# A sparse-feature evaluator: features in front, the head packed onto 128 partitions, the first transfers cut anew

## Chip, cores and metric

One core of a Trainium2 chip. The metric is the time of one execution in microseconds (us), the median of several. A profiled execution gives a trace: times in it count from the first instruction (the span), and its own time is somewhat longer than the span.

## What is computed

Two 0/1 matrices, `w_in` and `b_in`, of 1024 rows and 5128 features each go through one wide layer and three small ones:

```
w = w_in @ W_ft + b_ft                    # 5128 -> 128
b = b_in @ W_ft + b_ft
l0 = us * [w, b] + them * [b, w]          # us, them: 1024 x 1; l0: 1024 x 256
l0 = clip(l0, 0, 1)
l1 = clip(l0 @ W1 + b1, 0, 1)             # 256 -> 32
l2 = clip(l1 @ W2 + b2, 0, 1)             # 32 -> 32
y = l2 @ Wo + bo                          # 32 -> 1
```

All of it is float32. The two inputs are 42 MB, `W_ft` is 2.6 MB.

## The kernel before

**Tiles and groups.** 5120 features are 40 tiles of 128; the last 8 features and the bias `b_ft` form a small matmul of their own with 9 rows (L251, `add_rem`). The rows form four groups of 256. A group has 512 columns (256 rows of both inputs) and one PSUM bank, `ft`. Groups 0 to 2 are run whole (`FULL = 3`); the last is split into two halves of 128 rows (256 columns), the first half's 40 tiles ahead of the second's ("half-tiles").

**Stages.** The x data pass through a ring of five slots in SBUF (`x_ring`), each of 8 tiles (2 MB). SyncE issues the transfers: at the start a piece of the weights (L165) and a slot of x (L166) by turns, five of each; then a slot again as soon as VectorE has converted all of it (`converted`) and ScalarE has checked it (`checked`), L170. The last group comes in 13 pieces that shrink from 2 MB to 128 KB (`PIECES`, L176).

- ScalarE sums the low halves of each x value (L215, `sum_low`). Values that are exactly 0 or 1 give zero, and then x is exact in the matmul's reduced format. Otherwise a slower path behind `redo` runs everything again; it is not entered with these inputs.
- VectorE converts x in units of 1024 columns (2 tiles, or 4 half-tiles; L352, `convert`) into one of five buffers `x_unit`, and splits the weights, four tiles at a time, into a high and a low part (L342 to L346).
- TensorE (PE) does two matmuls for each tile, one with the high and one with the low weights (L244, L245, `multiply`).

**The head of a group** is woven into the next group's work. VectorE mixes the sums with `us` and `them` in four steps (L367 to L376, `mix`), PE does three layers (L257 to L266, `head_step`), and VectorE clips between them (L381, L386) and copies the result (L391). The layers have 32 outputs, so the head's tiles are 32 partitions by 256 (or 128) columns; layers 2 and 3 take their biases as one more row of the weights, and that row meets a row of ones in `l1` and `l2`. `us` and `them` are spread over the 128 partitions by eight passes on PE (L280) and copied by ScalarE (L225).

**Order.** It is written out by hand for each engine. In the last group `HEAD_AT` says after which unit of each half PE does the three head steps, `MIX_AFTER` and `CLIP_AFTER` after which converted unit VectorE mixes, clips and copies. Both engines run in order, so a wait of one holds up all its later work.

Of the kernel before, what the change touches and what calls it, by code (L numbers as in the profile page):

```python
# [23 lines left out]
P = 128  # L24
# [3 lines left out]
GR = 256  # L28
# [41 lines left out]
CHECKS = FULL * SLOTS + len(PIECES)  # L70


# [3 lines left out]
B1_AT = WO_AT + 1  # L76
WR_AT = B1_AT + L2
SMALL = WR_AT + L1


def build(nc, x_main, x_last, x_rem, w_main, small, sides, out):
    with ExitStack() as ctx:
# [13 lines left out]
        xr_sb = sb("xr_sb", [REM + 1, GROUPS * GC])  # L96
        small_sb = sb("small_sb", [P, SMALL])
        low_sums = sb("low_sums", [P, CHECKS])
# [4 lines left out]
        redo = sb("redo", [1, 1], I32)  # L103
        ut = sb("ut", [P, 2, ROWS])
        by_them = sb("by_them", [P, GC])
        mixed = sb("mixed", [P, GC])
        l0 = sb("l0", [P, 2, GR])
        l1 = sb("l1", [P, GR])
        l2 = sb("l2", [P, GR])
        y_sb = sb("y_sb", [1, ROWS])  # L110

        ft = ctx.enter_context(nc.psum_tensor("ft", [P, GROUPS, GC], F32))
        bc = ctx.enter_context(nc.psum_tensor("bc", [P, 4, 512], F32))
        by_us = bc[:, 3, :]
# [3 lines left out]
        w2 = small_sb[:, W2_AT:W2_AT + L3]  # L118
        wo = small_sb[:, WO_AT:WO_AT + 1]
        b1 = small_sb[0:1, B1_AT:B1_AT + L2]  # L120
        w_rem = small_sb[0:REM + 1, WR_AT:WR_AT + L1]

        x_landed = [sem(f"x_landed{c}") for c in range(SLOTS)]
        piece_landed = [sem(f"piece_landed{k}") for k in range(len(PIECES))]
        w_landed = [sem(f"w_landed{c}") for c in range(SLOTS)]
# [8 lines left out]
        ones_set = sem("ones_set")  # L134
        ut_spread = sem("ut_spread")
        ut_copied = sem("ut_copied")
# [14 lines left out]
        again_done = sem("again_done")  # L151

        def half_bank(h):
            return ft[:, (FULL + h) % GROUPS, 0:HC]
# [4 lines left out]
        def _(sp):  # L159
            def slot_free(r, c):  # L160
                sp.wait_ge(converted, UNITS * (r - 1) + SLOT_UNITS * (c + 1))
                sp.wait_ge(checked, SLOTS * (r - 1) + c + 1)
# [41 lines left out]

        @block.scalar
        def _(act):
            act.dma_start(ut[0:1, :, :], sides).then_inc(sides_landed, 16)
            act.dma_start(small_sb[:, :], small).then_inc(small_landed, 16)
            act.wait_ge(ones_set, 1)
            act.dma_start(xr_sb[0:REM, :], x_rem).then_inc(rem_landed, 16)  # L210
# [6 lines left out]
            for c in range(SLOTS):  # L217
                act.wait_ge(x_landed[c], 16)
                if c >= 2:
                    act.wait_ge(checked, c - 1)  # L220
                sum_low(c % 2, T * GC * c, T * GC * (c + 1), low_sums[:, c:c + 1])
                if c == 1:
                    for h in range(4):
                        act.wait_ge(ut_spread, h + 1)
                        nc.scalar.copy(ut[:, h // 2, 512 * (h % 2):512 * (h % 2) + 512],  # L225
                                       bc[:, h]).then_inc(ut_copied, 1)
            with act.Fori(1, FULL) as r:
                for c in range(SLOTS):
                    act.wait_ge(x_landed[c], 16 * (r + 1))
                    act.wait_ge(checked, SLOTS * r + max(c - 1, 0))  # L230
                    sum_low(c % 2, T * GC * c, T * GC * (c + 1), low_sums[:, bass.ds(SLOTS * r + c, 1)])
            for k, (a, b) in enumerate(PIECES):
                i = SLOTS * FULL + k
                act.wait_ge(piece_landed[k], 16)
                act.wait_ge(checked, i - min(k, 1))
                sum_low(k % 2, HC * a, HC * b, low_sums[:, i:i + 1])

        @block.tensor
        def _(pe):
            def multiply(bank, n, buf, w0, tiles, cols, start, stop):  # L240
                x = x_unit[:, buf, 0:tiles * cols].rearrange("p (t n) -> p t n", t=tiles)
                pe.wait_ge(converted, n + 1)
                for t in range(tiles):
                    nc.tensor.matmul(bank, w_high[:, w0 + t], x[:, t], start=start and t == 0, stop=False)  # L244
# [4 lines left out]
            def add_rem(bank, col, n, stop=False):  # L249

                return nc.tensor.matmul(bank, w_rem, xr_sb[:, bass.ds(col, n)], start=False, stop=stop)  # L251

            def head_step(i, s, n):

                if i == 0:
                    sums = bc[0:L2, 0, 0:n]
                    nc.tensor.matmul(sums, b1, ones_row[:, 0:n], start=True, stop=False)  # L257
                    pe.wait_ge(l0_ready, s + 1)
                    nc.tensor.matmul(sums, w1[0], l0[:, 0, 0:n], start=False, stop=False)  # L259
                    nc.tensor.matmul(sums, w1[1], l0[:, 1, 0:n], start=False, stop=True).then_inc(h1_done, 1)  # L260
                if i == 1:
                    pe.wait_ge(l1_ready, s + 1)
                    nc.tensor.matmul(bc[0:L3, 1, 0:n], w2, l1[:, 0:n], start=True, stop=True).then_inc(h2_done, 1)  # L263
                if i == 2:
                    pe.wait_ge(l2_ready, s + 1)
                    nc.tensor.matmul(bc[0:1, 2, 0:n], wo, l2[:, 0:n], start=True, stop=True).then_inc(hy_done, 1)  # L266

            def slot(r, c):
                for u in range(SLOT_UNITS * c, SLOT_UNITS * (c + 1)):
                    multiply(ft[:, r], UNITS * r + u, u % BUFFERS, UT * u, UT, GC, u == 0, u == UNITS - 1)  # L270

            for u in range(UNITS):
                if u % (WT // UT) == 0:
                    pe.wait_ge(w_split, 2 * (u // (WT // UT)) + 2)
                multiply(ft[:, 0], u, u % BUFFERS, UT * u, UT, GC, u == 0, u == UNITS - 1)
                if u == SLOT_UNITS - 1:
                    pe.wait_ge(ones_set, 2)
                    pe.wait_ge(sides_landed, 16)
                    for h in range(4):
                        nc.tensor.matmul(bc[:, h], ones_row[:, 0:P],  # L280
                                         ut[0:1, h // 2, 512 * (h % 2):512 * (h % 2) + 512],
                                         start=True, stop=True).then_inc(ut_spread, 1)
                if u == 2 * SLOT_UNITS - 1:
                    pe.wait_ge(rem_landed, 16)
                    pe.wait_ge(small_landed, 16)
                    add_rem(ft[:, 0], 0, GC)
            pe.wait_ge(ut_copied, 4)
            pe.wait_ge(ones_set, 6)
            with pe.Fori(1, FULL) as r:
                for c in range(SLOTS):  # L290
                    slot(r, c)
                    if c == 0:
                        add_rem(ft[:, r], r * GC, GC)
                    if 1 <= c < 4:
                        head_step(c - 1, r - 1, GR)

            for j, (a, b, _) in enumerate(HALF_UNITS):
                h = a // TILES
                i = j - h * FIRST_HALF
                multiply(half_bank(h), UNITS * FULL + j, j % BUFFERS, a - h * TILES, b - a, HC,  # L300
                         a % TILES == 0, b % TILES == 0)
                if i == 1:
                    add_rem(half_bank(h), FULL * GC + h * HC, HC)
                if i in HEAD_AT[h]:
                    head_step(HEAD_AT[h].index(i), FULL - 1 + h, (GR, HR)[h])
            last = STREAMS - 1
            head_step(0, last, HR)
            pe.wait_ge(low_maxed, 1)
            nc.tensor.matmul(low_total, low_max[:, :], ones_col[:, :], start=True, stop=True).then_inc(low_totalled, 1)
            head_step(1, last, HR)  # L310
            head_step(2, last, HR)

            pe.wait_ge(redo_known, 1)
            with pe.If(pe.value_load(redo[:, :], min_val=0, max_val=1) != 0):
                with pe.Fori(0, GROUPS) as g:
                    for c in range(SLOTS):
                        pe.wait_ge(again_landed[c], 32 * (g + 1))
                        for t in range(T):
                            mm = nc.tensor.matmul(ft[:, g], w_sb[:, T * c + t], x_full[:, c, t],
                                                  start=c == 0 and t == 0, stop=False)  # L320
                        mm.then_inc(again_used[c], 1)
                    add_rem(ft[:, g], g * GC, GC, stop=True).then_inc(again_done, 1)
                    for i in range(3):
                        head_step(i, g + STREAMS, GR)

        @block.vector
        def _(dve):
            nc.vector.memset(xr_sb[:, :], 1.0).then_inc(ones_set, 1)
            nc.vector.memset(ones_row[:, :], 1.0).then_inc(ones_set, 1)  # L329
            nc.vector.memset(l1[L2:2 * L2], 1.0).then_inc(ones_set, 1)  # L330
            nc.vector.memset(l1[2 * L2:], 1.0).then_inc(ones_set, 1)
            nc.vector.memset(l2[L3:2 * L3], 1.0).then_inc(ones_set, 1)
            nc.vector.memset(l2[2 * L3:], 1.0).then_inc(ones_set, 1)
            nc.vector.memset(ones_col[:, :], 1.0).then_inc(ones_set, 1)

            def split_weights(i):
# [4 lines left out]
                dve.wait_ge(w_landed[WT * i // T], 16)  # L341
# [37 lines left out]
            def clip_l1(s, n):  # L379
                dve.wait_ge(h1_done, s + 1)  # L380
                nc.vector.tensor_scalar(l1[0:L2, 0:n], bc[0:L2, 0, 0:n], 0.0, 1.0, ALU.max,  # L381
# [118 lines left out]
```

## Time and profile before

| | us |
|---|---|
| median of 3 runs (126.93 to 127.41) | 126.97 |
| the profiled execution | 127.24 |
| its span | 125.5 |
| PE busy | 105.6 (84%) |
| VectorE busy | 81.3 (65%) |
| ScalarE busy | 78.9 (63%) |
| GpSimd busy | 0.2 |
| transfers: 44.87 MB, mean rate over the span | 358 GB/s |

A busy share is an average over stages that have different limits; what sets the end is read from the chain of waits and from the last stage. Matmuls overlap in PE's pipeline, so the durations of neighbouring ones add up to more than the time that they take; the spacing of their starts, or the pieces of the chain, give that.

### The profile page before, as it was taken

How to read it: one execution, taken by the hardware profiler on the slowest of the kernel's cores; microseconds unless marked ns; L12 is line 12 of the kernel's file. 1: busy time of each engine (PE TensorE's matmuls, PEld its weight loads, DVE VectorE, ACT ScalarE, POOL GpSimd, SP SyncE). 2: the span in 40 equal slices, each digit the busy share in tenths (PEclk: the TensorE clock that was granted, in tenths of full speed). 3: DMA queues.
4: the chain of work that ended last, by engine and by line, in shares of the span. 5: the costliest groups of instructions: out<-in, count | busy, mean ns of one | idle time of the engine just before them, and what ended most of it. 6: DMA issues, size and time to landing. Idle time of an engine off the chain costs nothing.

```text
span 125.5 us, 1443 instructions
## 1 busy us (share of the span) xinstructions
PE 105.6 (84%) x470; PEld 73.5 (59%) x470; DVE 81.3 (65%) x158; ACT 78.9 (63%) x61; POOL 0.2 (0%) x4
## 2 busy tenths in 40 slices
PE   0004999999998889999896999999889999999941
PEld 0003752676885746576575574775579677777920
DVE  6806969498986937538448676466398266935561
ACT  0406469856475938569678687696696999950000
POOL 0000000000000000000000000000000000000000
PEclk9999995589999999999999999999999999999995
DMA  3999999999999999999999999999999999700000
GB/s 94 447 402 360 434 418 419 422 415 421 434 428 434 436 428 413 418 423 444 423 434 434 428 423 418 428 439 423 434 407 410 428 407 407 253 5 5 0 0 9
DMA packets 4923, 44.87 MB, mean 358 GB/s; under 512 B 554, under 2 KB 938, under 8 KB 2347
## 3 DMA queue, kind: packets, MB, share of 16 engines
q1 hardware_dynamic: 4754, 44.57, 85.4%
q10 hardware_dynamic: 162, 0.21, 0.5%
q8 instruction: 4, 0.07, 0.2%
q14 instruction: 3, 0.02, 0.1%
HBM read 44.77 MB, written 0.00 MB: 357 GB/s over the span
## 4 chain that ended last, share of the span: by engine, by line
DMA 62%; PE 23%; issue 6%; DVE 6%; ACT 0%; SPq 0%; ACTq 0%; DVEq 0%
DMA x_ring<-x_main 45%; DMA x_ring<-x_last 16%; PE ft L244 10%; PE ft L245 8%; DVE x_unit L352 3%; PE bc L266 1%; PE bc L263 1%; PE bc L259 1%; PE bc L260 1%; PE bc L257 1%; PE ft L251 0%; DVE w_low L346 0%; ACT low_copy L215 0%; DVE mixed L372 0%; DVE bc L367 0%
## 5 line engine op out<-in xcount | busy, mean ns | idle before, releaser
L215 ACT ACTIVATE low_copy<-x_ring 128x4096 uint8<-128x4096 uint16 (+7 forms) x28 | 73.9, 2639 | 29.0 <-DMA x_ring<-x_main 26.7
L244 PE MATMUL ft<-x_unit,w_high 128*128 128x512 f32 (+1 forms) x200 | 72.3, 376 | 15.5 <-DVE x_unit L352 15.5
L352 DVE CAST x_unit<-x_ring 128x1024 fp32r<-128x1024 f32 (+3 forms) x84 | 52.3, 658 | 28.1 <-DMA x_ring<-x_main 22.8
L245 PE MATMUL ft<-x_unit,w_low 128*128 128x512 f32 (+1 forms) x200 | 68.7, 358 | 0.0
L244 PEld LDWEIGHTS ft<-x_unit,w_high 128*128 128x128 f32 x200 | 39.1, 196 | 33.0 <-issue 15.6
L245 PEld LDWEIGHTS ft<-x_unit,w_low 128*128 128x128 f32 x200 | 39.3, 197 | 4.7
L346 DVE TENSOR_TENSOR w_low<-w_sb,w_cut 128x512 fp32r<-128x512 f32 x10 | 6.8, 684 | 0.0
L215 ACT ACTIVATION_READ_ACCUMULATOR low_copy<-x_ring 128x1 f32 (+1 forms) x28 | 5.2, 187 | 0.0
L381 DVE TENSOR_SCALAR l<-bc 32x256 f32<-32x256 f32 (+1 forms) x5 | 1.8, 357 | 5.2 <-PE bc L260 5.2
L280 PE MATMUL bc<-ut,ones_row 1*128 1x512 f32 x8 | 5.1, 798 | 0.0
L251 PE MATMUL ft<-xr_sb,small_sb 9*128 (+2 forms) x10 | 4.8, 554 | 0.0
L345 DVE CAST w_high<-w_cut 128x512 fp32r<-128x512 f32 x10 | 4.3, 427 | 0.3
L342 DVE TENSOR_SCALAR w_cut<-w_sb 128x512 uint32<-128x512 uint32 x10 | 4.2, 419 | 0.0
L367 DVE TENSOR_TENSOR bc<-ft,ut 128x512 f32 (+2 forms) x5 | 2.9, 585 | 1.5 <-PE ft L245 1.5
L259 PE MATMUL bc<-l,small_sb 128*32 128x256 f32 (+1 forms) x10 | 2.7, 348 | 1.3 <-DVE l L376 1.3
L386 DVE TENSOR_SCALAR l<-bc 32x256 f32<-32x256 f32 (+1 forms) x5 | 1.8, 356 | 2.7 <-PE bc L263 2.7
L215 ACT ACT_TABLE_LOAD x1 | 1.3, 1283 | 3.3 <-DVE ones_row L329 3.3
L391 DVE COPY y_sb<-bc 1x256 f32 (+2 forms) x5 | 1.8, 356 | 2.4 <-PE bc L266 2.4
L263 PE MATMUL bc<-l,small_sb 128*32 128x256 f32 (+1 forms) x10 | 2.8, 361 | 0.3 <-DVE l L381 0.3
L266 PE MATMUL bc<-l,small_sb 128*1 128x256 f32 (+1 forms) x10 | 2.7, 359 | 0.4 <-DVE l L386 0.4
L280 PEld LDWEIGHTS bc<-ut,ones_row 1*128 1x128 f32 x8 | 1.7, 221 | 2.2 <-issue 2.2
L372 DVE TENSOR_TENSOR mixed<-bc,by_them 128x512 f32<-128x512 f32 (+1 forms) x5 | 2.9, 580 | 0.1
(26 smaller groups left out, 21.3 us busy)
## 6 DMA issues: line engine op xcount, KB each, us to landing
x_ring<-x_main SPq DMA_DIRECT2D x15, 2048.0 KB, 21.8
x_ring<-x_last SPq DMA_DIRECT2D x2, 2048.0 KB, 20.5
x_ring<-x_last SPq DMA_DIRECT2D x3, 1024.0 KB, 18.2
w_sb<-w_main SPq DMA_DIRECT2D x5, 512.0 KB, 15.3
x_ring<-x_last SPq DMA_DIRECT2D x1, 768.0 KB, 19.7
x_ring<-x_last SPq DMA_DIRECT2D x1, 640.0 KB, 16.8
x_ring<-x_last SPq DMA_DIRECT2D x1, 512.0 KB, 17.7
x_ring<-x_last SPq DMA_DIRECT2D x2, 256.0 KB, 18.5
```

Of the source, the lines that this page charges most:

```text
L215: nc.scalar.activation(low_copy[:, buf, 0:b - a], low, ACT.Copy, accum_out=place).then_inc(checked, 1)
L244: nc.tensor.matmul(bank, w_high[:, w0 + t], x[:, t], start=start and t == 0, stop=False)
L245: mm = nc.tensor.matmul(bank, w_low[:, w0 + t], x[:, t], start=False, stop=stop and t == tiles - 1)
L251: return nc.tensor.matmul(bank, w_rem, xr_sb[:, bass.ds(col, n)], start=False, stop=stop)
L259: nc.tensor.matmul(sums, w1[0], l0[:, 0, 0:n], start=False, stop=False)
L263: nc.tensor.matmul(bc[0:L3, 1, 0:n], w2, l1[:, 0:n], start=True, stop=True).then_inc(h2_done, 1)
L266: nc.tensor.matmul(bc[0:1, 2, 0:n], wo, l2[:, 0:n], start=True, stop=True).then_inc(hy_done, 1)
L280: nc.tensor.matmul(bc[:, h], ones_row[:, 0:P], ut[0:1, h // 2, 512 * (h % 2):512 * (h % 2) + 512], start=True, stop=True).then_inc(ut_spre ...
L342: nc.vector.tensor_scalar(w_cut[:, i % 2].bitcast(U32), w.bitcast(U32), HIGH_BITS, None, ALU.bitwise_and).then_inc(w_masked, 1)
L345: nc.vector.tensor_copy(high, w_cut[:, i % 2]).then_inc(w_split, 1)
L346: nc.vector.tensor_tensor(low, w, w_cut[:, i % 2], ALU.subtract).then_inc(w_split, 1)
L352: nc.vector.tensor_copy(x_unit[:, buf, 0:b - a], x_ring[:, a:b]).then_inc(converted, 1)
```

## The change

- The last features and `b_ft` open each sum instead of joining it later: `begin_sums`, five matmuls before any other, with `x_rem` brought in by four transfers, one group for each 32 partitions. The two halves of the last group get a bank each.
- `us` and `them` are spread by one GpSimd instruction (`partition_broadcast`); PE's eight passes and ScalarE's four copies go.
- The head is packed: the rows of a group are dealt to four blocks of 32 partitions (`Q = 4`), so the tiles are 128 partitions by 64 (or 32) columns. Layer 0 becomes eight matmuls into four blocks, layers 1 and 2 one matmul each with block-diagonal weights that GpSimd builds (`w2_sb`, `wo_sb`). Biases come as matmuls of one row (`add_bias`), ahead of each layer.
- The first slot of x comes in two parts of 4 tiles; the weights in two transfers, tiles 0 to 7 first, then 8 to 39.
- In the last group the mix of group 2 is done in one go after unit 3 (it was one step after each of units 1 to 4), and the first half's head steps come one unit earlier.

```diff
-HEAD_AT = ((5, 7, 9), (3, 5, 7))
-MIX_AFTER = ({1: (0,), 2: (1,), 3: (2,), 4: (3,)}, {1: (0, 1, 2, 3)})
-CLIP_AFTER = ((6, 8, 9), (4, 6, 8))
+HEAD_AT = ((4, 6, 8), (3, 5, 7))
+MIX_AFTER = (3, 1)
+CLIP_AFTER = ((6, 8), (4, 6, 8))
+Q = P // L2
+FIRST_CUTS = (0, 4, 8, 16, 24, 32, 40)
+W_CUTS = (0, 8, 40)
...
-            for c in range(SLOTS):
-                sp.dma_start(w_sb[:, T * c:T * c + T], w_main[:, T * c:T * c + T]).then_inc(w_landed[c], 16)
-                sp.dma_start(x_full[:, c], x_main[0, :, T * c:T * c + T]).then_inc(x_landed[c], 16)
+            for k, (a, b) in enumerate(FIRST):
+                if k < len(W_FIRST):
+                    c, d = W_FIRST[k]
+                    sp.dma_start(w_sb[:, c:d], w_main[:, c:d]).then_inc(w_landed[k], 16)
+                sp.dma_start(x_ring[:, GC * a:GC * b],
+                             x_main[0, :, a:b].rearrange("p t n -> p (t n)")).then_inc(first_landed[k], 16)
...
+        @block.gpsimd
+        def _(pool):
+            nc.gpsimd.memset(w2_sb[:, :], 0.0).then_inc(blocks_cleared, 1)
+            nc.gpsimd.memset(wo_sb[:, :], 0.0).then_inc(blocks_cleared, 1)
+            pool.wait_ge(blocks_cleared, 2)
+            pool.wait_ge(small_landed, 16)
+            for q in range(Q):
...
+            pool.wait_ge(sides_landed, 16)
+            nc.gpsimd.partition_broadcast(ut[:, :, :].rearrange("p k n -> p (k n)"), sides_sb[:, :]).then_inc(ut_spread, 1)
...
+            for g in range(GROUPS):
+                act.dma_start(xr_sb[32 * g:32 * g + REM, :], x_rem[:, GC * g:GC * g + GC]).then_inc(rem_landed, 16)
+            act.dma_start(sides_sb[:, :], sides).then_inc(sides_landed, 16)
+            act.dma_start(bias_sb[:, :], biases).then_inc(biases_landed, 16)
...
+            def begin_sums(bank, g, a=0, b=GC):
+                rows = slice(32 * g, 32 * g + REM + 1)
+                nc.tensor.matmul(bank, small_sb[rows, WR_AT:WR_AT + L1], xr_sb[rows, a:b], start=True, stop=False)
+            def add_bias(i, n):
+                nc.tensor.matmul(head_sums(i, n), head_bias[i], ones_row[:, 0:n // Q], start=True, stop=False)
+            def layer(i, s, n):
...
+                    for q in range(Q):
+                        for side in range(2):
+                            x = l0[:, side, 0:n].rearrange("p (h q r) -> p h q r", q=Q, r=HR // Q)[:, :, q]
+                            mm = nc.tensor.matmul(sums[L2 * q:L2 * q + L2], w1[side], x, start=False, stop=side == 1)
...
+            pe.wait_ge(small_landed, 16)
+            pe.wait_ge(rem_landed, 16 * GROUPS)
+            for g in range(FULL):
+                begin_sums(ft[:, g], g)
+            for h in range(2):
+                begin_sums(half_bank(h), FULL, HC * h, HC * h + HC)
...
+            pe.wait_ge(y_ready, last)
+            for i in range(3):
+                add_bias(i, HR)
+            layer(0, last, HR)
```

## Rows read from the trace of the kernel before

**Rows 1.** The page, 40 slices of 3.1 us: what the DMAs moved.
```profile
GB/s 94 447 402 360 434 418 419 422 415 421 434 428 434 436 428 413 418 423 444 423 434 434 428 423 418 428 439 423 434 407 410 428 407 407 253 5 5 0 0 9
```

**Rows 2.** Timeline of ScalarE: start, duration in us, instruction, idle time before it.
```profile
90.54 3.62 ACT L215 ACTIVATE low_copy<-x_ring 128x4096 uint8<-128x4096 uint16 x1 [1.08 <-DMA x_ring<-x_last]
...
95.44 3.62 ACT L215 ACTIVATE low_copy<-x_ring 128x4096 uint8<-128x4096 uint16 x1 [1.19 <-DMA x_ring<-x_last]
```

**Rows 3.** Timeline, all engines, from the last big matmul on.
```profile
119.04 0.43 DVE L367 TENSOR_TENSOR bc<-ft,ut 128x256 f32<-128x256 f32 x1 [1.48 <-PE ft L245]
...
120.64 0.14 PEld L259 LDWEIGHTS bc<-l,small_sb 128*32 128x32 f32 x2 [1.57 <-DVE l L376]
...
121.30 0.28 DVE L381 TENSOR_SCALAR l<-bc 32x128 f32<-32x128 f32 x1 [0.63 <-PE bc L260]
...
121.63 0.14 PEld L263 LDWEIGHTS bc<-l,small_sb 128*32 128x32 f32 x2 [0.45 <-DVE l L381]
...
122.19 0.28 DVE L386 TENSOR_SCALAR l<-bc 32x128 f32<-32x128 f32 x1 [0.55 <-PE bc L263]
122.52 0.09 PEld L266 LDWEIGHTS bc<-l,small_sb 128*1 128x1 f32 x2 [0.75 <-DVE l L386]
...
123.14 0.28 DVE L391 COPY y_sb<-bc 1x128 f32<-1x128 f32 x1 [0.68 <-PE bc L266]
```

**Rows 4.** Timeline of PE, the first matmul of group 2.
```profile
67.02 0.49 PE L244 MATMUL ft<-x_unit,w_high 128*128 128x512 f32 x1 [1.06 <-DVE x_unit L352]
```

**Rows 5.** DMA issues: count, size, us from issue to landing.
```profile
small_sb<-small ACTq DMA_DIRECT2D x1, 128.5 KB, 9.3
```

**Rows 6.** The chain of waits in order of time: start, us, what.
```profile
98.13 0.12 PE ft L244
...
98.36 0.55 PE bc L257 x2
98.91 0.55 PE bc L259 x2
99.46 0.43 PE bc L260 x2
99.89 0.32 PE ft L244
...
102.21 0.55 PE bc L263 x2
...
105.07 0.52 PE bc L266 x2
...
110.92 0.33 PE bc L257 x2
111.25 0.34 PE bc L259 x2
111.58 0.22 PE bc L260 x2
...
113.62 0.34 PE bc L263 x2
...
115.39 0.31 PE bc L266 x2
```

**Rows 7.** Groups of instructions by line and shape: busy us, mean ns; idle before.
```profile
L251 PEld LDWEIGHTS ft<-xr_sb,small_sb 9*128 9x128 f32 x10 | 1.5, 184 | 1.3 <-issue 1.1
...
L381 DVE TENSOR_SCALAR l<-bc 32x256 f32<-32x256 f32 x3 | 1.2, 409 | 2.5 <-PE bc L260 2.5
...
L259 PEld LDWEIGHTS bc<-l,small_sb 128*32 128x32 f32 x10 | 0.7, 108 | 3.0 <-DVE l L376 1.6 <-issue 1.4
```

**Rows 8.** Timeline, 106 to 109 us: the second half's mix and third unit.
```profile
106.57 0.41 DVE L367 TENSOR_TENSOR bc<-ft,ut 128x256 f32<-128x256 f32 x1
...
108.01 1.76 DVE L352 CAST x_unit<-x_ring 128x1024 fp32r<-128x1024 f32 x3
...
108.75 0.39 PE L244 MATMUL ft<-x_unit,w_high 128*128 128x256 f32 x1 [0.22 <-DVE x_unit L352]
```

More of the change, by code:

```diff
@@ L75, with build @@
 WO_AT = W2_AT + L3
-B1_AT = WO_AT + 1
-WR_AT = B1_AT + L2
+WR_AT = WO_AT + 1
 SMALL = WR_AT + L1
-def build(nc, x_main, x_last, x_rem, w_main, small, sides, out):
+FIRST_CUTS = (0, 4, 8, 16, 24, 32, 40)
+FIRST = list(zip(FIRST_CUTS, FIRST_CUTS[1:]))
+W_CUTS = (0, 8, 40)
+W_FIRST = list(zip(W_CUTS, W_CUTS[1:]))
+def build(nc, x_main, x_last, x_rem, w_main, small, biases, sides, out):
     with ExitStack() as ctx:
@@ L239, in _, with multiply @@
         def _(pe):
-            def multiply(bank, n, buf, w0, tiles, cols, start, stop):
+            def multiply(bank, n, buf, w0, tiles, cols, stop):
                 x = x_unit[:, buf, 0:tiles * cols].rearrange("p (t n) -> p t n", t=tiles)
@@ L243, in multiply @@
                 for t in range(tiles):
-                    nc.tensor.matmul(bank, w_high[:, w0 + t], x[:, t], start=start and t == 0, stop=False)
+                    nc.tensor.matmul(bank, w_high[:, w0 + t], x[:, t], start=False, stop=False)
                     mm = nc.tensor.matmul(bank, w_low[:, w0 + t], x[:, t], start=False,
@@ L261, in head_step @@
                 if i == 1:
                     pe.wait_ge(l1_ready, s + 1)
-                    nc.tensor.matmul(bc[0:L3, 1, 0:n], w2, l1[:, 0:n], start=True, stop=True).then_inc(h2_done, 1)
+                    nc.tensor.matmul(sums, w2_sb[:, :], l1[:, 0:m], start=False, stop=True).then_inc(h2_done, 1)
                 if i == 2:
                     pe.wait_ge(l2_ready, s + 1)
[L266 to L270, printed above, removed]
+                    nc.tensor.matmul(sums, wo_sb[:, :], l2[:, 0:m], start=False, stop=True).then_inc(hy_done, 1)
@@ L274, in _ @@
                     pe.wait_ge(w_split, 2 * (u // (WT // UT)) + 2)
[L275 to L288, printed above, removed]
-            with pe.Fori(1, FULL) as r:
[L290 to L295, printed above, removed]
+                multiply(ft[:, 0], u, u % BUFFERS, UT * u, UT, GC, u == UNITS - 1)
@@ L297, in _ @@
+            pe.wait_ge(ones_set, 3)
+            pe.wait_ge(biases_landed, 16)
+            pe.wait_ge(blocks_set, 2 * Q)
+            with pe.Fori(1, FULL) as r:
+                for u in range(UNITS):
+                    multiply(ft[:, r], UNITS * r + u, u % BUFFERS, UT * u, UT, GC, u == UNITS - 1)
+                    if u in (5, 9, 13):
+                        add_bias((u - 5) // 4, GR)
+                        layer((u - 5) // 4, r - 1, GR)
             for j, (a, b, _) in enumerate(HALF_UNITS):
@@ L311, in _ @@
-            head_step(2, last, HR)
+            layer(1, last, HR)
+            layer(2, last, HR)
             pe.wait_ge(redo_known, 1)
             with pe.If(pe.value_load(redo[:, :], min_val=0, max_val=1) != 0):
+                for g in range(GROUPS):
+                    begin_sums(ft[:, g], g)
                 with pe.Fori(0, GROUPS) as g:
@@ L318, in _ @@
                         for t in range(T):
-                            mm = nc.tensor.matmul(ft[:, g], w_sb[:, T * c + t], x_full[:, c, t],
-                                                  start=c == 0 and t == 0, stop=False)
+                            mm = nc.tensor.matmul(ft[:, g], w_sb[:, T * c + t], x_full[:, c, t], start=False,
+                                                  stop=c == SLOTS - 1 and t == T - 1)
                         mm.then_inc(again_used[c], 1)
-                    add_rem(ft[:, g], g * GC, GC, stop=True).then_inc(again_done, 1)
                     for i in range(3):
-                        head_step(i, g + STREAMS, GR)
+                        add_bias(i, GR)
+                        layer(i, g + STREAMS, GR)
         @block.vector
@@ L423, in _ @@
                 convert(UNITS * FULL + j, j % BUFFERS, HC * a, HC * b)
-                if i == 1:
+                if i == MIX_AFTER[h]:
                     dve.wait_ge(unit_used, UNITS * FULL + h * FIRST_HALF)
-                for m in MIX_AFTER[h].get(i, ()):
-                    mix(m, s, bank, row, n)
+                    for m in range(4):
+                        mix(m, s, bank, row, n)
                 if i == CLIP_AFTER[h][0]:
@@ L445, in _ @@
             clip_l2(s, HR)
-            copy_y(s, row, HR)
+            copy_y(s, row // Q, HR)
             dve.wait_ge(redo_known, 1)
@@ L476 @@
         small[:, at:at + L2] = np.asarray(L0_rec_W1)[L1 * k:L1 * k + L1]
-    small[:L2, W2_AT:W2_AT + L3] = np.asarray(L0_rec_W2)
-    small[L2, W2_AT:W2_AT + L3] = np.asarray(L0_rec_b2)
-    small[:L3, WO_AT:WO_AT + 1] = np.asarray(L0_rec_Wo)
-    small[L3, WO_AT:WO_AT + 1] = np.asarray(L0_rec_bo)
-    small[0, B1_AT:B1_AT + L2] = np.asarray(L0_rec_b1)
-    small[:REM, WR_AT:WR_AT + L1] = w_ft[flat:]
-    small[REM, WR_AT:WR_AT + L1] = np.asarray(L0_rec_b_ft)
+    for q in range(Q):
+        small[L2 * q:L2 * q + L2, W2_AT:W2_AT + L3] = np.asarray(L0_rec_W2)
+        small[L3 * q:L3 * q + L3, WO_AT:WO_AT + 1] = np.asarray(L0_rec_Wo)
+    for g in range(GROUPS):
+        small[32 * g:32 * g + REM, WR_AT:WR_AT + L1] = w_ft[flat:]
+        small[32 * g + REM, WR_AT:WR_AT + L1] = np.asarray(L0_rec_b_ft)
+    biases = [np.tile(np.asarray(b).reshape(-1), Q) for b in (L0_rec_b1, L0_rec_b2, L0_rec_bo)]
     arrays = {
@@ L489 @@
         "small": small,
-        "sides": np.stack([np.asarray(r_us), np.asarray(r_them)]).reshape(1, 2, ROWS),
+        "biases": np.concatenate(biases).reshape(1, -1),
+        "sides": np.stack([np.asarray(r_us), np.asarray(r_them)]).reshape(1, 2 * ROWS),
     }
```

143 lines of the change are left out of this document (68 added, 75 removed).

## Prediction

> **What bounds the kernel now.** I read four views in this order: the page's slices, ScalarE's timeline (it starts on a piece of x as soon as it has landed), the chain of waits, and the PE and VectorE timelines of the last 30 us. The slices show 400 to 447 GB/s from the second to the 34th (360 in the fourth) and next to nothing after the 35th of 40 [rows 1]: up to about 109 us the DMA engines are never without work. ScalarE starts on the first piece of the last group at 90.54 and on the second at 95.44, 4.9 us apart for 2 MB [rows 2], so PE's work on that group cannot begin earlier than the bytes allow. From there on the chain leaves the DMAs: PE works until the last mix starts at 119.04, and a serial tail of small steps ends at 123.42 (123.14 + 0.28) [rows 3], with the output's transfer up to 125.5 behind it. So two things set the end: when the second piece lands, and what PE has to do from there on, plus the tail. Work before 90 us counts only if it makes PE or a transfer late. PE is not late there: at the start of group 2 it stands waiting 1.06 us for a cast, which waits for a landing [rows 4].
>
> **First slots and weights.** The bytes are the same. The first x part comes after 1.5 MB instead of 2.6, which buys nothing at the end, since a 2 MB slot is refilled while four others, 20 us of transfers, are queued. Larger weight transfers may run a little better, x in smaller parts a little worse; nothing prices that, so I bound it by 0.3 us either way (a sixteenth of one slot's 4.9) and take -0.1. PE now waits at its start for the small table and the last features. The table took 9.3 us to land [rows 5]; four transfers of features queue behind it, so PE begins at 11 to 13 us, now at 11.2. Five opening matmuls follow, ten passes: 6 x 0.42 + 4 x 0.215 = 3.4 us by the pace of L260, 0.82 ns a column [rows 6], and up to twice that if PE still runs at the lower of its two clock levels. But L280's eight passes of 512 columns, 3.4 us by the same pace, are gone from PE's first group, and so is its L251. PE reaches the end of group 0 within about 2 us of now. Each later group gives back 0.9 us (its L251) beside the 1 us that it waits already, so up to some 4 us of lateness is gone by 90 us. Sum so far: -0.1.
>
> **Sides by GpSimd.** Off the path if done before about 40 us, when VectorE first mixes; the cover is the 25 us from the landing of the sides to there. No row shows a GpSimd operation of this size: from below it costs 0, from above see rival (2). I take 0.
>
> **A pass of the packed layer.** L260's two passes take 0.43 us with 256 columns and 0.22 with 128 [rows 6]: 0.215 and 0.11 each, 0.82 ns a column, almost no fixed part. So 64 columns stream in 0.058 and 32 in 0.031. Two loads of 32-wide weights start 0.03 apart (0.14 for two of 0.108) [rows 3, 7]; with each load exposed it would be 0.088 and 0.061. From above, a pass should not outlast one of 128 columns on the same weights, 0.11. I take 0.065 and 0.045, near the streaming time, since the passes stand back to back.
>
> **The head steps, full size (256 rows).** Now: step 0 is 0.55 + 0.55 + 0.43, steps 1 and 2 are 0.55 and 0.52, and the first matmul after each takes 0.32 instead of 0.12: 1.73 + 0.75 + 0.72 = 3.20 [rows 6]. New: a bias is L257's fixed 0.12 (0.55 - 0.43) plus two short passes, 0.12, plus 0.08 where weights are 128 wide instead of 32 (0.184 against 0.108 a load) [rows 7]: 0.32, and 0.24 for the last. Layer 0 has 4 x 2 matmuls of two passes: 0.12 + 16 x 0.065 = 1.16. Layer 1 is 0.32, layer 2 is 0.24. With 0.2 for each restart: 1.68 + 0.84 + 0.68 = 3.20. No change.
>
> **Half size (128 rows).** Now 0.33 + 0.34 + 0.22 + 0.2 = 1.09, 0.54 and 0.51, together 2.14 [rows 6]. New: bias 0.11 + 0.06 + 0.08 = 0.25, layer 0 0.12 + 16 x 0.045 = 0.84, restart 0.2, so 1.29; step 1 0.25 + 0.25 + 0.2 = 0.70; step 2 0.17 + 0.17 + 0.2 = 0.54; together 2.53. Here the packed form costs 0.4.
>
> **First half of the last group.** The second piece lands at 95.44, and its cast puts unit 4 at about 96.15 in both kernels, so taking L251 out here only lengthens a wait. The mix after i = 3 fits before the landing too: four casts of 0.6 from 90.54 on, then some 2.4 us for four steps on 512 columns (1.44 on 256, rows 8). From unit 4 on, six units of eight matmuls at 0.12 are 5.76. Now three of them restart after a wait (0.6) and the heads are 3.20: 9.56, to 105.7; the chain has 105.59 (105.07 + 0.52) [rows 6]. New: the heads come one unit earlier and VectorE has casts in hand, so one restart is left: 5.76 + 0.2 + 3.20 = 9.16, to 105.3. VectorE has then copied y, which now waits until 105.6.
>
> **The mix of the second half.** This is the largest term. Now VectorE begins it at 106.57, behind the late copy and one more cast, ends at 108.01, casts, and PE starts the third unit at 108.75 [rows 8], with an L251 and a wait before it. New: the mix starts as the last unit of the first half ends, 105.3, takes the same 1.44, and cast and start another 0.74: 107.5. PE's two units in hand (1.9) do not quite cover that. PE is 1.25 us earlier; the same units and 0.4 more of heads follow, so it ends 0.85 earlier, at 118.1. The last pieces, landed by 110, don't stop it.
>
> **The tail** [rows 3]. The mix keeps its four steps; the three biases (0.7) hide in PE's 1.57 us of waiting for it. Layer 0 from start to clip is 0.66 now; four passes of 0.11 out, sixteen of 0.045 in: +0.28. Layer 1 (0.56) loses 2 x 0.08 and gains 0.08: -0.08. Layer 2 (0.62): -0.16. A clip of 256 columns takes 0.41 and of 128 0.28, 1.0 ns a column [rows 3, 7], so of 32 columns 0.18: three times -0.10. Together -0.26. The output has the same 4 KB.
>
> **Sum:** -0.1 - 0.85 - 0.26 = -1.2 us. The profiled execution took 127.24, which gives 126.0; it stands 0.27 above the median of 126.97, which gives 125.8. I forecast 125.9.
>
> **Rivals.** (1) Slower: the short passes of layer 0 take as long as 128-column ones, 0.11, because each waits for its own weights. That is 16 x 0.045 at full size and 32 x 0.065 in the half-size head and the tail, +2.8: 128.7. It decides from about 0.025 us a pass above mine. For it speaks that a load of 32-wide weights lasts 0.108; against it that two of them start 0.03 apart. Chance 0.15.
>
> (2) Slower: GpSimd makes VectorE late. In the first group VectorE splits all weights and casts every unit, in the order in which PE needs them, so a hold-up there makes PE late by as much, and what exceeds the 4 us given back by 90 us reaches the end; with my gain of 1.2 it decides from about 5 us. A hold-up of 6 gives 127.9. Fetching GpSimd's code by the same DMA engines belongs here: what it takes from them delays every landing. The Trainium skill ("SBUF — State Buffer", SBUF: two separate sides) says that a GpSimd instruction and certain VectorE instructions take the ports they share for a whole instruction, while the other stands still; no run here shows the two together. Chance 0.12.
>
> (3) No change: PE finds another wait in the second half, for instance for casts behind clips that now wait for a longer head, and gives back 0.85 of the 1.25. Then PE ends where it does now, and 126.6 is left. For it speaks that VectorE and PE wait for each other by turns throughout that stretch; against it that the late copy is gone. Chance 0.15.
>
> (4) Faster still: the four column groups of layer 0 run side by side. If sixteen passes take the time of eight, 0.5 is saved once and 0.36 twice: 124.7. Nothing in the trace speaks for it, since all its matmuls begin at partition 0. The Trainium skill ("TensorE: Matmul & The Clock Gate", Part 3) says that matmuls whose outputs lie in different groups of 32 partitions can run concurrently, 2.38 times faster for three. Against it here: four passes of one group follow each other before the next group comes. Chance 0.10.
>
> **Numbers.** My own case has 0.48, from 125.2 to 126.5. About 0.5%, 0.63 us, is what a measurement of this kernel can tell from no change: faster means under 126.3, slower over 127.6. Faster: 0.42 of mine, 0.10 of (4), 0.03 of (3), so 0.55. Slower: 0.12 of (1), whose passes may be only half as slow, and 0.08 of (2), so 0.20. The rest, 0.25, is the same. The range 124.7 to 128.1 takes in (3), (4), most of (2) and half the price of (1), and leaves out some 0.15.
>
> **What would show it.** Landings of the last group within 0.4 us of 90.5 and 95.4; no PE wait before the fourth and sixth unit after the second landing; the second half's third unit near 107.5; layer 0 of a half-size head 0.84 us long, its passes 0.045 apart; PE done near 118.1; the small clips 0.18. It goes wrong if landings move by more than 0.5 (weights, code fetches), if layer 0 takes over 1.5 us, or if VectorE shows a gap beside GpSimd's broadcast and PE no longer waits for a landing at 90 us.

## The result, and the profile after

The changed kernel takes **123.62 us** (median of four runs, 123.22 to 123.91), the one before 127.02 on the same chip (126.93 to 127.41). The ratio is 0.9725, 95% interval [0.969, 0.9759]: 2.7% faster, where 125.9 us was forecast with a range from 124.7 to 128.1. The sign was right and the size was not: the gain is some 3.4 us instead of 1.1, and the time lies below the range.

The profiled execution took 123.22 (the lowest of the four) against 127.24, a difference of 4.02 us. I split it at two points that both traces show: ScalarE's start on the second piece of the last group, and the start of the last mix. First ScalarE's timeline of the kernel after, in the columns of [rows 2]; its early rows are wanted further down.

```profile
45.56 3.62 ACT L248 ACTIVATE low_copy<-x_ring 128x4096 uint8<-128x4096 uint16 x1 [1.65 <-DMA x_ring<-x_main]
...
50.47 3.62 ACT L248 ACTIVATE low_copy<-x_ring 128x4096 uint8<-128x4096 uint16 x1 [1.19 <-DMA x_ring<-x_main]
...
89.53 3.62 ACT L248 ACTIVATE low_copy<-x_ring 128x4096 uint8<-128x4096 uint16 x1 [1.09 <-DMA x_ring<-x_last]
...
94.42 3.62 ACT L248 ACTIVATE low_copy<-x_ring 128x4096 uint8<-128x4096 uint16 x1 [1.18 <-DMA x_ring<-x_last]
```

Then the chain of waits of the kernel after, from the second landing on (start, us, what). It answers to [rows 6] and, from 115.96 on, to [rows 3].

```profile
96.39 0.36 PE bc L284 x2
96.75 0.38 PE bc L295 x16
...
99.24 0.36 PE bc L284 x2
99.60 0.36 PE bc L299 x2
...
101.92 0.20 PE bc L284 x2
102.12 0.20 PE bc L302 x2
...
103.52 0.42 DVE by_us L393
...
104.97 0.70 DVE x_unit L378
...
105.72 0.39 PE ft L273
...
107.89 0.33 PE bc L284 x2
108.23 0.28 PE bc L295 x15
...
115.96 0.42 DVE by_us L393
...
117.56 0.43 PE bc L295 x12
...
118.01 0.20 DVE l L407
...
118.25 0.42 PE bc L299 x2
...
118.70 0.20 DVE l L412
...
118.95 0.24 PE bc L302 x2
...
119.21 0.18 DVE y_sb L417
```

L284 is a bias, L295 is layer 0, L299 and L302 are layers 1 and 2. Layer 0 has sixteen passes; where the chain counts 15 or 12, records are missing, and its length still runs from start to end.

| stretch | before | after | change | forecast |
|---|---|---|---|---|
| second landing at | 95.44 | 94.42 | -1.02 | -0.1 |
| from there to the last mix | 23.60 | 21.54 | -2.06 | -0.85 |
| from there to y copied | 4.38 | 3.43 | -0.95 | -0.26 |
| sum | | | -4.03 | -1.21 |

What the reader is to see: layer 0 of a full-size head is 0.38 us long and that of a half-size head 0.28. The forecast had 1.16 and 0.84 for them.

### The profile page after: what moved, and what is told of

It reads as the page before. It is cut to its first block, busy times and chain, and to the rows that moved or that the text cites. A ratio compares the mean times of both kernels' runs of the same rounds, so it can differ in the third digit from the quotient of the medians.

```text
span 121.4 us, 1596 instructions
## 1 busy us (share of the span) xinstructions
PE 94.7 (78%) x542; PEld 71.6 (59%) x542; DVE 77.4 (64%) x154; ACT 77.2 (64%) x59; POOL 4.7 (4%) x15
## 4 chain that ended last, share of the span: by engine, by line
DMA 66%; PE 16%; DVE 7%; issue 7%; SPq 2%; ACT 0%; ACTq 0%; DVEq 0%
DMA x_ring<-x_main 49%; DMA x_ring<-x_last 17%; PE ft L273 7%; PE ft L274 6%; DVE x_unit L378 3%; PE bc L284 1%; PE bc L299 1%; SPq L181 1%; PE bc L295 1%; DVE mixed L398 1%; DVE by_us L393 1%; SPq L180 1%; DVE by_them L395 1%; DVE w_low L372 0%; PE bc L302 0%
## 5 line engine op out<-in xcount | busy, mean ns | idle before, releaser
L274 PE MATMUL ft<-x_unit,w_low 128*128 128x512 f32 (+1 forms) x200 | 67.5, 352 | 0.0
L378 DVE CAST x_unit<-x_ring 128x1024 fp32r<-128x1024 f32 (+3 forms) x84 | 51.0, 662 | 21.0 <-DMA x_ring<-x_main 18.7
L281 PE MATMUL ft<-xr_sb,small_sb 9*128 9x512 f32 (+1 forms) x10 | 2.1, 947 | 10.3 <-DMA xr_sb<-x_rem 10.3
L284 PE MATMUL bc<-ones_row,bias_sb 1*128 1x64 f32 (+3 forms) x30 | 5.2, 260 | 0.0
L284 PEld LDWEIGHTS bc<-ones_row,bias_sb 1*128 1x128 f32 (+1 forms) x30 | 3.3, 148 | 3.1 <-issue 2.1
L407 DVE TENSOR_SCALAR l<-bc 128x64 f32<-128x64 f32 (+1 forms) x5 | 1.1, 212 | 5.6 <-PE bc L295 5.6
L412 DVE TENSOR_SCALAR l<-bc 128x64 f32<-128x64 f32 (+1 forms) x5 | 1.1, 212 | 5.3 <-PE bc L299 5.3
L393 DVE TENSOR_TENSOR by_us<-ft,ut 128x512 f32 (+2 forms) x5 | 2.9, 580 | 1.9 <-PE ft L274 1.9
L398 DVE TENSOR_TENSOR mixed<-by_us,by_them 128x512 f32<-128x512 f32 (+1 forms) x5 | 2.9, 586 | 0.2
L395 DVE TENSOR_TENSOR by_them<-ft,ut 128x512 f32 (+2 forms) x5 | 2.9, 575 | 0.0
L295 PE MATMUL bc<-l,small_sb 128*32 128x64 f32 (+1 forms) x80 | 2.1, 216 | 0.9 <-DVE l L402 0.9
```

Source lines behind the costliest of these rows:

```text
L284: nc.tensor.matmul(head_sums(i, n), head_bias[i], ones_row[:, 0:n // Q], start=True, stop=False)
L295: mm = nc.tensor.matmul(sums[L2 * q:L2 * q + L2], w1[side], x, start=False, stop=side == 1)
L378: nc.vector.tensor_copy(x_unit[:, buf, 0:b - a], x_ring[:, a:b]).then_inc(converted, 1)
L393: nc.vector.tensor_tensor(us, rows(bank), side(0), ALU.mult).then_inc(mix_step, 1)
L395: nc.vector.tensor_tensor(them, rows(bank), side(1), ALU.mult).then_inc(mix_step, 1)
L398: nc.vector.tensor_tensor(rows(mixed[:, 0:2 * n]), us, them[:, :, ::-1], ALU.add).then_inc(mix_step, 1)
```

## The experiments

Runs with the same kernel before are compared with each other; the changed kernel's 123.62 comes from a chip where the kernel before took 127.02, so its ratio is the better yardstick across chips.

**Where the short layer 0 comes from.** My theory after the result: matmuls into different blocks of 32 partitions run side by side, which the forecast had only as rival (4). The rival to it: short passes are simply cheaper than streaming suggests, wherever they write. This kernel lets the eight matmuls of layer 0 all write into the first block of 32 partitions, at four places in the columns. It leaves layer 0's result out of what follows, so its output is not the reference's.

```diff
-mm = nc.tensor.matmul(sums[L2 * q:L2 * q + L2], w1[side], x, start=False, stop=side == 1)
+mm = nc.tensor.matmul(bc[0:L2, 0, 128 + m * q:128 + m * q + m], w1[side], x, start=side == 0, stop=side == 1)
```

> Changed kernel, but layer 0's eight matmuls write to one block of 32 partitions, at four different column places, instead of to four blocks; same count of passes, columns and weights (what layer 0 gives is left out of the result, which only has the biases from there on). If the four column groups of PE work side by side, sixteen passes in one group go at the streaming pace, some 0.06 us at 64 columns and 0.035 to 0.045 at 32: layer 0 takes 0.9 to 1.0 instead of 0.38 at full size and 0.5 to 0.7 instead of 0.28 at half size and in the tail, and the time is 124.4 to 124.9. Rival: a short pass simply costs 0.02 to 0.025, whatever the group: layer 0 stays at 0.4 and 0.3, and the time at 123.6.

It took 124.81 (124.66 to 124.97), ratio 0.9829 [0.9817, 0.9842], so some 1.2 us of the gain is gone. Its chain of waits, a full-size head, a half-size one and the tail:

```profile
96.61 0.36 PE bc L284 x2
96.97 1.01 PE bc L295 x16
...
109.05 0.62 PE bc L295 x16
...
118.64 0.70 PE bc L295 x16
```

Same matmuls, same weights, same columns, one block instead of four: 1.01 us instead of 0.38, 0.62 instead of 0.28, and 0.70 instead of 0.45 (118.01 less 117.56) in the tail. The differences, 0.63 + 0.34 + 0.25, make 1.22; the medians differ by 1.19. (The two profiled executions differ by 1.75: in one_group's the second landing came 0.22 later, at 94.64, and layer 1 of the tail took 0.65 at a granted clock of 0.50 instead of 0.42.) The single starts in the two traces show the overlap directly. In one_group each pass of a full-size layer 0 starts 0.056 us behind the one before it; in the kernel after the sixteen start in four sets of four, each set within 0.04 us, and the last three sets 0.056 apart. In one block a pass takes 0.063 and 0.039 us, close to the forecast's 0.065 and 0.045; in four blocks 0.024 and 0.018. So the price of a pass was right for passes behind each other, and wrong in that they are not. The Trainium skill ("TensorE: Matmul & The Clock Gate", Part 3) says that matmuls whose outputs lie in different groups of 32 partitions can run concurrently, with 2.38 times the speed for three groups; here four groups give 2.7 times with 64 columns and 2.2 times with 32, so the runs agree that they do.

**Order of the blocks.** The forecast doubted the overlap because four passes of one block follow each other. This kernel exchanges the two loops, so that neighbouring matmuls always lie in different blocks.

```diff
-for q in range(Q):
-    for side in range(2):
+for side in range(2):
+    for q in range(Q):
```

> Changed kernel with layer 0's two loops exchanged: the four blocks follow each other for one side, then again for the other, so the group changes every two passes instead of every four. If the gain of the packed layer is work of different column groups side by side, the sixteen passes take no longer than 0.38 at 64 columns and 0.28 at 32, perhaps 0.25 and 0.2, and the time is 123.2 to 123.6. Rival: what runs side by side is only the end of one group with the start of the next, or each change of group costs something: then the order shows, and if a change costs, eight changes in the place of four make layer 0 longer than now, 123.8.

It took 123.42 (123.25 to 123.64), ratio 0.9701 [0.9676, 0.9726], which can't be told from the change. Layer 0 is 0.36 long at full size instead of 0.38. The doubt was about something that hardly matters.

**What packing is worth in all.** `Q = 1`: the head is 32 partitions wide again, 256 or 128 columns, with everything else of the change, its bias matmuls included.

```diff
-Q = P // L2
+Q = 1
-head_bias = [bias_sb[:, 0:P], bias_sb[:, P:2 * P], bias_sb[:, 2 * P:2 * P + Q]]
+head_bias = [bias_sb[:, 0:L2], bias_sb[:, L2:L2 + L3], bias_sb[:, L2 + L3:L2 + L3 + 1]]
```

> Changed kernel with the head unpacked again (one block of 32 partitions, 256 or 128 columns, biases still as matmuls ahead of the layers); all else as changed. If the packed head carries most of what was not forecast, the full-size head steps take 3.2 us or more on PE again instead of 2.3, the half-size ones 2.2 to 2.5 instead of 2.1, and the tail is 0.9 longer: 125.2 to 126. Rival: the order of the head steps and the features in front did it, and the packing gives only the tail's short clips: 123.9 to 124.3.

It took 126.69 (126.49 to 127.48), ratio 0.9984 [0.997, 0.9997], above the 125.2 to 126 that was expected. Its chain of waits, the three biases (L286) and layer 0 of a full-size head:

```profile
97.02 0.54 PE bc L286 x2
97.56 0.98 PE bc L297 x4
...
100.65 0.54 PE bc L286 x2
...
103.84 0.52 PE bc L286 x2
```

Without packing nearly all of the gain is gone: 3.07 us more than the change. That is not packing against the head of before, though. This form has three bias matmuls in each head where the kernel before had one [rows 6]; the two added ones cost 0.54 + 0.52 here at full size. Packing shrinks exactly these: the three biases are 0.36 + 0.36 + 0.20 in the change. Layer 0, 0.98 us, is about as long as in one_group (1.01), where the same columns were cut into sixteen passes for one block; without the overlap packing gives layer 0 nothing.

**The place of the heads.** Two kernels, one from each side: the change with the first half's head steps put back by one unit, and the kernel before with them brought forward by one.

```diff
 # late_heads, from the changed kernel
-HEAD_AT = ((4, 6, 8), (3, 5, 7))
+HEAD_AT = ((5, 7, 9), (3, 5, 7))
 # before_early_heads, from the kernel before
-HEAD_AT = ((5, 7, 9), (3, 5, 7))
-CLIP_AFTER = ((6, 8, 9), (4, 6, 8))
+HEAD_AT = ((4, 6, 8), (3, 5, 7))
+CLIP_AFTER = ((6, 8, 8), (4, 6, 8))
```

> Changed kernel with the first half's head steps again after units 5, 7 and 9. If the late copy of y is what delayed the second half's mix, the mix starts about 0.6 us later after the second landing than now (9.1 us) and the third unit as well, with waits of PE before units 7 and 9 in addition: 124.1 to 124.5. Rival: only the length of the head steps matters, not their place: 123.6.

> The kernel before with the first half's head steps after units 4, 6 and 8 and the copy of y no longer behind the last unit of that half; nothing else changed. If the late copy holds up the second half's mix in the kernel before, its mix starts 0.7 to 0.9 us earlier after the second landing (now 11.1 us), and the end comes 0.4 to 0.8 earlier, less than the mix because PE still has the last features (0.6) between its second and third unit: 126.1 to 126.6. Rival: the order alone does nothing: 126.9.

The first took 124.16 (124.09 to 124.25), ratio 0.9781 [0.9769, 0.9794], 0.5 us more than the change by the medians and 0.7 by the ratios. The second took 126.00 (125.92 to 126.14), ratio 0.9912 [0.9887, 0.9937], 1.1 us by the ratio below its own kernel before, where 0.4 to 0.8 was expected. Their chains of waits, first late_heads, then before_early_heads:

```profile
105.81 0.70 DVE x_unit L378
...
106.55 0.39 PE ft L273
```

```profile
103.60 0.52 PE bc L266 x2
...
107.81 0.32 PE ft L244
...
118.05 0.43 DVE bc L367
...
121.83 0.28 DVE y_sb L391
```

In late_heads the third unit of the second half starts 12.08 us after its second landing (94.47); in the change 11.30 (105.72 less 94.42). In before_early_heads it is 12.46 (landing at 95.35) against 13.31 in the kernel before [rows 2, 8]. So the place of the heads is worth 0.8 us at that unit in either form, by the mechanism that was forecast: the copy of y no longer stands between the first half's end and the mix. The remaining part in before_early_heads is, in its profiled execution, the tail: 4.06 us from the last mix to y copied instead of 4.38. The clock, below, goes with that.

**The new front.** The changed kernel with the old cuts of x and weights.

```diff
-FIRST_CUTS = (0, 4, 8, 16, 24, 32, 40)
-W_CUTS = (0, 8, 40)
-CHECKED_FIRST = 6
+FIRST_CUTS = (0, 8, 16, 24, 32, 40)
+W_CUTS = (0, 8, 16, 24, 32, 40)
+CHECKED_FIRST = 5
```

> Changed kernel with the first transfers as before: five pieces of weights and five whole slots by turns. If the new front brought the second landing of the last group from 95.4 to 94.4, it goes back by 0.3 to 1.0 us and so does the end: 123.9 to 124.6. Rival: landings differ from run to run by as much, or something else moved them: the second landing stays within 0.3 of 94.4 and the time at 123.6.

It took 123.63 (123.51 to 123.84), ratio 0.9742 [0.9728, 0.9756]; the second landing is at 94.74, 0.32 later than in the change's trace, but between the 94.42 and 95.05 that kernels with the new front show. The new front gives nothing that can be measured.

**The sides alone.** The kernel before, with GpSimd spreading `us` and `them`, and PE's L280 and ScalarE's L225 gone.

```diff
+        @block.gpsimd
+        def _(pool):
+            pool.wait_ge(sides_landed, 16)
+            nc.gpsimd.partition_broadcast(ut[:, :, :].rearrange("p k n -> p (k n)"), sides_sb[:, :]).then_inc(ut_spread, 1)
```

> The kernel before with one part of the change alone: the sides' table is spread by GpSimd's broadcast, and PE's four L280 matmuls and ScalarE's four copies are gone from group 0. What is disputed is why the second piece of the last group lands some 0.6 us earlier in the kernels of the changed family (about 94.8 against 95.4), with the difference arising between 46 and 51 us. If the sides by GpSimd cause it, by leaving ScalarE and PE free in group 0: second landing at 94.7 to 95.0, time 126.3 to 126.5, ratio about 0.996. If they do not (the forecast took 0 for this part): landing within 0.2 of 95.4 and time within 0.3 of the kernel before. If GpSimd held up VectorE (rival 2): slower.

It took 126.89 (126.62 to 127.03), ratio 0.9995 [0.9986, 1.0004]: no change, and the second landing stays at 95.31. The sides cost nothing and do not bring the landing forward. What this run shows of the landing comes in the last section.

**On from the change.** In the change PE stands 0.88 us before the last group's first unit, as it did in the kernel before (0.87), and 0.80 before the fifth unit; each time a landing of 2 MB sets that. Two kernels follow it up: the last group's first 4 MB in four pieces, and with that the mix of group 2 in two portions.

```diff
 # small_pieces
-CUTS = (0, 16, 32, 40, 48, 56, 62, 67, 71, 74, 76, 78, 79, 80)
+CUTS = (0, 8, 16, 24, 32, 40, 48, 56, 62, 67, 71, 74, 76, 78, 79, 80)
 # split_mix, besides
-MIX_AFTER = (3, 1)
+MIX_AFTER = ({3: (0, 1), 5: (2, 3)}, {1: (0, 1, 2, 3)})
```

> Changed kernel with the last group's first two pieces of 16 half-tiles cut into four of 8; nothing else. If PE's idle 0.9 us before the last group and 0.8 us before its fifth unit are waits for whole 2 MB pieces, PE starts the group as soon as group 2 is done and the fifth unit waits only for the mix: third unit of the second half about 1 us earlier, 122.4 to 122.9. Rival: the mix in one go after unit 3 (2.5 us) now delays casts whose data have landed, and PE gains nothing: 123.6.

> As small_pieces, and the mix of group 2 in two parts, two steps after unit 3 and two after unit 5, with the first half's head steps after units 5, 7 and 8. If PE is then never without work from the end of group 2 on, it ends some 2 us earlier than in the changed kernel: 121.4 to 122.0. Rival: VectorE cannot keep ahead, or the last pieces (landed by 109.5) or the checks on ScalarE become the limit: 122.5 or more.

small_pieces took 122.35 (122.11 to 122.44), ratio 0.9618 [0.9591, 0.9644]; split_mix took 121.37 (121.06 to 121.64), ratio 0.9538 [0.9506, 0.957]. The second was run once more:

> split_mix once more, beside the others on this chip: it leaves the packed head as in the change, cuts the last group's first four pieces to 1 MB and mixes in two portions. If its gain is one of the stretch behind the landings, it repeats near 121.4, ratio about 0.955.

121.38 (121.03 to 121.44), ratio 0.9557 [0.9541, 0.9573]. This version beats both. Its chain of waits: the first head, the third unit of the second half, the last mix, the copy of y.

```profile
95.67 0.36 PE bc L284 x2
...
104.04 0.39 PE ft L273
...
114.30 0.42 DVE by_us L393
...
117.54 0.18 DVE y_sb L417
```

The last mix starts 1.66 us earlier than in the change, although the group's first 4 MB are no sooner complete (95.05): PE has done more of it by then, and from the group's start to its third unit of the second half it waits only once, 0.32 us before that unit.

## Why the prediction missed

**The step that failed: the time of layer 0, "sixteen passes", in the head steps.** The forecast put 16 x 0.065 and 16 x 0.045 us, one pass behind the other, after a start of 0.12. The runs showed 0.38 and 0.28 for the whole: passes in four blocks overlap, one_group is the proof. Rival (4) was this mechanism, with a chance of 0.10, and its own price (sixteen passes in the time of eight) was also short: they take the time of six. I gave it so little because all matmuls of the trace before begin at partition 0, which was no evidence against it, only none for it, and because four passes of one block follow each other, which hardly matters (0.38 against side_major's 0.36). A full-size head came out at 2.30 us by the forecast's way of counting (its steps, with each first matmul after one counted above its usual 0.12), against 3.20 forecast; layer 0 is 0.78 of the 0.90. A half-size one came out at 2.06 against 2.53; layer 0 is 0.56 there, and the biases and layers cost 0.1 more than forecast. With the tail's 0.49 (0.94 forecast, 0.45 measured) the term is 1.83 us too large, of the 2.8 that the forecast missed. one_group divides it: 1.22 is the overlap, and 0.61 is what its 1.01, 0.62 and 0.70 lie below the forecast's 1.16, 0.84 and 0.94, the start of 0.12 and the 0.045 above all.

**Second, the tail: -0.95 instead of -0.26.** Layer 0 takes 0.45 from start to clip, 0.66 before; the forecast had it 0.28 longer instead of 0.21 shorter, the same failed step. The clips measure 0.20, 0.20 and 0.18, as forecast (0.18). Of the other 0.2 most goes with PE's clock, which the forecast did not look at. Stretches of the two last layers: PE's busy time is the second column, the granted clock the seventh. First the kernel before, then before_early_heads (the same head), then the kernel after.

```profile
121.60:122.50 0.90, 0.52 (x2) 0.14 (x2) 0.32 (x2) 0.00 (x0) 0.00 (x0) 0.61 0.00 0
122.50:123.50 1.00, 0.59 (x2) 0.09 (x2) 0.28 (x1) 0.00 (x0) 0.00 (x0) 0.50 0.00 0
```

```profile
120.60:121.40 0.80, 0.41 (x2) 0.14 (x2) 0.33 (x2) 0.00 (x0) 0.00 (x0) 1.00 0.00 0
121.40:122.20 0.80, 0.38 (x2) 0.09 (x2) 0.28 (x1) 0.00 (x0) 0.00 (x0) 1.00 0.00 0
```

```profile
118.20:118.90 0.70, 0.41 (x2) 0.30 (x2) 0.24 (x2) 0.00 (x0) 0.00 (x0) 1.00 0.00 0
118.90:119.40 0.50, 0.22 (x2) 0.09 (x2) 0.18 (x1) 0.00 (x0) 0.00 (x0) 0.73 0.00 0
```

In the kernel before the granted clock fell in layer 1, after PE had stood through the mix, and layer 2 ran at 0.50, the 1.2 GHz level. The same two matmuls at 2.4 GHz take 0.41 and 0.38 instead of 0.52 and 0.59: about 0.3 us of the tail was clock. In the kernel after, the clock falls only in its last matmul. That this is the change's doing is not shown: old_front, with the same tail, ran layer 1 at 0.53 and took 0.64 us for it instead of 0.42, and before_pool_sides, with the tail of before, ran layer 1 at 1.00 in 0.42 and layer 2 at 0.50 in 0.60. At a clock of 1.00 the packed layer 1 is no shorter than the old one, 0.42 in the kernel after and in before_early_heads, where -0.08 was forecast. The forecast took [rows 3] as the price of the layers themselves.

**Third, the landing: -1.02 instead of -0.1, in this execution.** The profiled execution was the lowest of its four. Over the six traces of the changed kernel and its variants with the same pieces (one_group, unpacked, late_heads, old_front, side_major) the second landing lies between 94.42 and 95.05, on average 94.7; in three of the kernel before and its variants at 95.31 to 95.44. So some 0.7 us is common to them on average, and the rest differs from trace to trace. Neither the front (old_front) nor the sides (before_pool_sides) alone is the cause, which stays open. The last section has what goes with it. That landings could move by more than 0.5 through code fetches stands in the forecast as a way to go wrong; it had no price in the sum.

**What held.** The mix of the second half, called the largest term, went by its forecast mechanism: in the chain the mix begins (103.52) right behind the first half's last matmul, takes 1.45, and cast and start follow at 104.97 and 105.72. Counted from the landing the unit came 2.01 us earlier; 1.25 was forecast, and the 0.76 between them is mostly the shorter head (0.90 below the forecast). From there to the last mix PE needs 10.24 us, before 10.29; 10.6 was forecast, with the half-size head as the difference. PE began at 10.35, a little below the 11 to 13 us forecast, and at 90 us it waits 0.88 for a cast: what it was late at the start is gone by then. (L280's eight passes, which the forecast priced at 3.4 us, had taken 5.07 in the kernel before, from 17.29 on, with a granted clock of 0.71 over that stretch and 0.50 at its end; nothing at 90 us hangs on it.) GpSimd's broadcast takes 2.29 us from 11.93 on, while VectorE waits for the second part of x (10.64 to 15.54), and nothing is late for it:

```profile
11.93 2.29 POOL L234 PARTITION_BROADCAST ut<-sides_sb  x1 [5.28 <-DMA sides_sb<-sides]
```

**The rivals.** (1), passes of 0.11, and (2), GpSimd as a hindrance, did not happen. (3), PE finding another wait, did not either: behind the second landing PE stands only for the two casts that the chain shows, at 95.18 and 105.72. (4) did, with more behind it than its price.

**What is accounted for.** By the runs: the overlap of the blocks 1.2 us; the place of the heads 0.5 to 0.8; the landing 0.6 to 0.7, with its cause open. The remainder of 3.4, some 0.9, is put down to the narrower clips, layers 1 and 2, and the L251 that is gone, less the added biases; in the two profiled executions about 0.3 of it is the clock of the tail. No run took these apart.

## What to carry to other kernels

When an edit moves small matmuls to different blocks of output partitions, count their passes both ways, one behind the other and side by side, and let both set the range: the absence of a case in the trace is no evidence. Read the granted clock of a serial tail before taking its rows as prices, since the same two matmuls stood at 0.41 and 0.38 us in one trace and at 0.52 and 0.59 in another. A helper that is late by one step in front of a serial chain (here the copy of y ahead of a mix) was worth 0.8 us, a third of a packed head, and costs a line or two to move.

## What the runs showed that I had not expected

**Passes below their streaming time.** Sixteen passes of 32 columns in 0.28 us are 0.018 each, first one included. The Trainium skill ("TensorE: Matmul & The Clock Gate", Part 1) has start to start never below about 25 ns, however short the matmul is. With 64 columns the passes here, 0.024, lie at that figure, with 32 columns below it; the measurement decides.

**The opening matmuls.** Five matmuls, ten passes, were forecast at 3.4 us. PE's timeline of the kernel after (columns as in [rows 4]):

```profile
10.35 2.09 PE L281 MATMUL ft<-xr_sb,small_sb 9*128 9x512 f32 x10 [10.35 <-DMA xr_sb<-x_rem]
12.37 0.80 PE L273 MATMUL ft<-x_unit,w_high 128*128 128x512 f32 x1
...
13.39 0.63 PE L273 MATMUL ft<-x_unit,w_high 128*128 128x512 f32 x1
13.81 0.63 PE L274 MATMUL ft<-x_unit,w_low 128*128 128x512 f32 x1
```

They are done in 2.02, though the next matmuls, 512 columns each, start 0.42 to 0.43 apart (13.39, 13.81), which would make 3.4. That is a slow pace besides: from 16.86 us on the same matmuls start 0.23 apart. The five take their nine rows from four different groups of 32 input partitions, and the trace has four of the ten passes start within 0.02 us at 10.35 and four more within 0.05 at 11.33; one pass each starts by itself at 10.96 and 11.81. So these overlap too. No kernel was made with all five in one group, and what it saves does not reach the end.

**Landings and code fetches.** Between 40 and 56 us one landing in each trace, or two, comes 5.3 to 5.9 us after the one before it instead of the usual 4.9, and in these gaps or just ahead of them the trace shows transfers of instructions by the same DMA engines: one of 16 KB and one of 8 KB. In the kernel after both fall between 40 and 46 us, and only the landing at 45.56 is stretched (5.36 after 40.20); the next follows in 4.91 (45.56 to 50.47, above). In the kernel before, the 16 KB come after 46 us, and a second landing is stretched. ScalarE's timeline of the kernel before, then of before_pool_sides:

```profile
46.11 3.62 ACT L215 ACTIVATE low_copy<-x_ring 128x4096 uint8<-128x4096 uint16 x1 [1.97 <-DMA x_ring<-x_main]
...
51.49 3.62 ACT L215 ACTIVATE low_copy<-x_ring 128x4096 uint8<-128x4096 uint16 x1 [1.67 <-DMA x_ring<-x_main]
```

```profile
45.88 3.62 ACT L220 ACTIVATE low_copy<-x_ring 128x4096 uint8<-128x4096 uint16 x1 [1.64 <-DMA x_ring<-x_main]
...
50.78 3.62 ACT L220 ACTIVATE low_copy<-x_ring 128x4096 uint8<-128x4096 uint16 x1 [1.18 <-DMA x_ring<-x_main]
...
56.25 3.62 ACT L220 ACTIVATE low_copy<-x_ring 128x4096 uint8<-128x4096 uint16 x1 [1.76 <-DMA x_ring<-x_main]
```

In before_pool_sides the 16 KB come between 50.3 and 50.5 us, just ahead of the gap that begins at 50.78, and the long gap has moved with them: 4.90, then 5.47. The two go together in every trace of the study, and the half microsecond is still there at the last landing. The stretch does not follow the bytes, though: the 8 KB alone go with 5.69 in the kernel before, both transfers together with 5.36 in the kernel after. Nor is it the whole difference: 0.26 of the 0.7 on average is there at the landing near 40 us already (40.42 to 40.53 against 40.09 to 40.30). That the fetch delays the landing is likely and not shown: no kernel was made that differs in the fetch alone, and why it falls earlier in the changed kernel stays open.
